# Segment sums of the attention loop with the one-hots stationary, in two halves of the partitions, and gathers gated by a free buffer alone

### Which function is being tuned?

```python
score = K[src_idx] * Q[dst_idx] * (1.0 / np.sqrt(D_HEAD)) * E
score = jnp.exp(jnp.clip(jnp.sum(score, axis=-1, keepdims=True), -5.0, 5.0))
msg = V[src_idx] * score
wV = jax.ops.segment_sum(msg, dst_idx, num_segments=N)
Z = jax.ops.segment_sum(score, dst_idx, num_segments=N)
h_attn = (wV / (Z + 1e-06)).reshape(N, D_MODEL)
```

### What does the change do?

The sums' operands change places: the one-hots [128, 64] of a tile are now stationary, and the moving operand is a tile's 128 messages with its 8 exponentials behind them, 136 columns. Even tiles accumulate in partitions 0 to 63 of PSUM, odd tiles in 64 to 127. ScalarE therefore writes the exponentials once per head, no longer spread over the 16 features. The sums come out with nodes on the partitions, so ScalarE copies them to SBUF (the 8 sums of exponentials spread over 128 columns), and TensorE multiplies the copies with a [128, 64] matrix of two identities, which adds the halves and turns the result; VectorE's addition waits for that. GpSimd's wait for the turned one-hots is taken out; its wait for a free buffer stays.

```diff
@@ -1546,12 +1546,16 @@
                 OHT = sb("l2_onehot_t", [P, 2, 4, P])
                 PR = sb("l2_products", [P, TILES, D])
                 SC = sb("l2_scores", [P, 2, 3, TILES * HEADS])
-                EXM = sb("l2_exp_scores_messages", [P, 2, 2, TILES, D])
-                EX, MSG = EXM[:, 0, :, :, :], EXM[:, 1, :, :, :]
+                MC = D + HEADS
+                MEB = sb("l2_messages_exps", [P, NP])
+                ME = MEB[:, 0:2 * TILES * MC].rearrange("p (q t c) -> p q t c", q=2, t=TILES)
+                MSG, EX = ME[:, :, :, 0:D], ME[:, :, :, D:MC]
+                TS = sb("l2_window_sums", [P, 2, 2 * D])
+                FOLD = sb("l2_fold", [P, W])
 
 
                 KVR = BAS.rearrange("p a h e -> p (a h e)").rearrange("p (b d) -> p b d", d=2 * D)
-                QR = EXM.rearrange("p a q t d -> p (a q t d)")[:, 0:NP]
+                QR = MEB[:]
                 RS = sb("l2_inv_std", [P, NB])
                 c_pe, c_act, c_dve, _, inv = centre("ln2", HT, QR, RS)
                 QR = QR.rearrange("p (b d) -> p b d", d=D)
@@ -1566,13 +1570,14 @@
                 BLW = sb("w3_lo_weighted", [P, SL, TB, P])
 
                 T_PS, IOTA, Q_PS, S_PS, B_PS = ps[0], ps[1], big_ps[:, 2:4, :], [ps[4], ps[5]], [ps[6], ps[7]]
-                E_AT = 2 * W
+                E_AT, BACK = MC, 4 * W
 
                 a_set, a_iota, a_exz = sem("l2_bases"), sem("l2_iota"), sem("l2_exps_z")
                 a_g, a_qw = pair("l2_kv_in", NS), pair("l2_q_in", NS)
-                a_oh, a_t, a_oht, a_q, a_pr, a_sc, a_ex, a_msg, a_sum, a_add = (
+                a_oh, a_t, a_oht, a_q, a_pr, a_sc, a_ex, a_msg, a_sum, a_ts, a_back, a_add = (
                     sem(f"l2_{s}") for s in ("onehots", "turned", "turned_read", "q_picked", "products_made", "score_steps", "exps",
-                                             "messages_made", "summed", "added"))
+                                             "messages_made", "summed", "sums_copied", "sums_turned", "added"))
+                a_fold = sem("l2_fold_made")
 
                 def rows(i):
 
@@ -1627,8 +1632,6 @@
                             if g >= NS:
                                 pool.wait_ge(a_msg, g - NS + 1)
 
-                            if g >= 1:
-                                pool.wait_ge(a_t, g)
                             for t in range(TILES):
                                 pool.indirect_dma_start(
                                     out=KV[:, k, t, :], out_offset=None, in_=t_kv,
@@ -1650,8 +1653,16 @@
                             if g >= 2:
                                 act.wait_ge(a_add, g - 1)
                             nc.scalar.activation(S_PS[g % 2][:, E_AT:E_AT + TILES * HEADS], SC[:, g % 2, 2, :], ACT.Exp).then_inc(a_ex, 1)
-                            nc.scalar.activation(EX[:, g % 2, :, :].rearrange("p t (h d) -> p (t h) d", d=DH),
-                                                 SC[:, g % 2, 2, :, None].to_broadcast([P, TILES * HEADS, DH]), ACT.Exp).then_inc(a_exz, 1)
+                            nc.scalar.activation(EX[:, g % 2, :, :], SC[:, g % 2, 2, :].rearrange("p (t h) -> p t h", h=HEADS),
+                                                 ACT.Exp).then_inc(a_exz, 1)
+
+                        def sums_out(g):
+                            act.wait_ge(a_sum, g + 1)
+                            if g >= 2:
+                                act.wait_ge(a_back, g - 1)
+                            nc.scalar.copy(TS[:, g % 2, 0:D], S_PS[g % 2][:, 0:D])
+                            nc.scalar.copy(TS[:, g % 2, D:2 * D].rearrange("p (h d) -> p h d", d=DH),
+                                           S_PS[g % 2][:, D:MC, None].to_broadcast([P, HEADS, DH])).then_inc(a_ts, 1)
 
                         def weights(j):
                             act.wait_ge(b_lb, j + 1)
@@ -1681,6 +1692,8 @@
                         nc.scalar.copy(IOTA[:, 0:BLK * NB], iota400[:, 0:BLK * NB]).then_inc(a_iota, 1)
                         turned(0)
                         for g in range(NR):
+                            if g:
+                                sums_out(g - 1)
                             if g + 1 < NR:
                                 turned(g + 1)
                             weights(2 * g)
@@ -1689,6 +1702,7 @@
                                 columns(2 * g - 1)
                             weights(2 * g + 1)
                             columns(2 * g)
+                        sums_out(NR - 1)
                         columns(NBK - 1)
                         used = NBK % 8 * BLK
                         nc.scalar.activation(BAS[:, 0, :, used:P], iota400[:, None, 0:P - used].to_broadcast([P, NB, P - used]), ACT.Copy,
@@ -1721,15 +1735,16 @@
                         def add(g):
                             b = dve.value_load(basei[0:1, g:g + 1], min_val=0, max_val=LAST)
                             s = S_PS[g % 2]
-                            dve.wait_ge(a_sum, g + 1)
+                            dve.wait_ge(a_back, g + 1)
                             if g:
                                 dve.wait_ge(a_add, g)
                             else:
                                 dve.wait_ge(q_z, 1)
-                            V.tensor_tensor(ACZ[:, :, bass.ds(b, W)], ACZ[:, :, bass.ds(b, W)], s[:, 0:2 * W].rearrange("p (z w) -> p z w", z=2),
+                            V.tensor_tensor(ACZ[:, :, bass.ds(b, W)], ACZ[:, :, bass.ds(b, W)], s[:, BACK:BACK + 2 * W].rearrange("p (z w) -> p z w", z=2),
                                             ALU.add).then_inc(a_add, 1)
 
                         V.tensor_scalar(basef[:], base0[:], float(LAST), None, ALU.min).then_inc(a_set, 1)
+                        V.tensor_tensor(FOLD[:], ident[:, 0:W], ident[:, W:2 * W], ALU.add).then_inc(a_fold, 1)
                         dve.wait_ge(a_set, 1)
                         V.tensor_copy(basei[:], basef[:]).then_inc(a_set, 1)
                         c_dve(dve)
@@ -1802,12 +1817,22 @@
                             pe.wait_ge(a_msg, g + 1)
                             if g >= 2:
                                 pe.wait_ge(a_add, g - 1)
-                            for t in range(TILES):
-                                nc.tensor.matmul(s[:, 0:W], MSG[:, g % 2, t, :], OH[:, g % 3, t, :], start=(t == 0), stop=(t == TILES - 1))
                             pe.wait_ge(a_exz, g + 1)
                             for t in range(TILES):
-                                last = nc.tensor.matmul(s[:, W:2 * W], EX[:, g % 2, t, :], OH[:, g % 3, t, :], start=(t == 0), stop=(t == TILES - 1))
+                                a = t % 2 * W
+                                last = nc.tensor.matmul(s[a:a + W, 0:MC], OH[:, g % 3, t, :], ME[:, g % 2, t, :],
+                                                        start=(t < 2), stop=(t >= TILES - 2), skip_group_check=True)
                             last.then_inc(a_sum, 1)
+
+                        def back(g):
+
+                            s, q = S_PS[g % 2], g % 2
+                            if g == 0:
+                                pe.wait_ge(a_fold, 1)
+                            pe.wait_ge(a_ts, g + 1)
+                            nc.tensor.matmul(s[:, BACK:BACK + W], TS[:, q, 0:D], FOLD[:], start=True, stop=True)
+                            nc.tensor.matmul(s[:, BACK + W:BACK + 2 * W], TS[:, q, D:2 * D], FOLD[:],
+                                             start=True, stop=True).then_inc(a_back, 1)
 
                         def block_(j):
                             pe.wait_ge(b_oh, j + 1)
@@ -1840,11 +1865,13 @@
                                 turn(g + 1)
                             if g:
                                 block_(2 * g - 1)
+                                back(g - 1)
                             if g + 1 < NR:
                                 pick(g + 1)
                             block_(2 * g)
                             sums(g)
                         block_(NBK - 1)
+                        back(NR - 1)
                 retire()
```

### What does the profiler show before the change?

The page is one execution under the profiler, slowest core; times in us unless marked ns, Lnnn a source line. Parts: engine busy times, 40 slices in busy tenths (PEclk is TensorE's granted clock), DMA queues, the critical chain, the costliest instruction groups (busy, mean ns, idle before and its releaser), DMA issues. The chain is left out here.

```text
span 2785.5 us, 39241 instructions
## 1 busy us (share of the span) xinstructions
PE 2364.9 (85%) x13967; PEld 1935.9 (69%) x13968; DVE 1637.5 (59%) x3602; ACT 1225.8 (44%) x2932; POOL 808.6 (29%) x848
## 2 busy tenths in 40 slices
PE   6999999899999988777878787788777878786799
PEld 5999999445454678667777777777777777775444
DVE  5999999000000299856766676677666667664300
ACT  4999999000000188533434443443444434433400
POOL 3000000000000000035656665666555556550000
PEclk7999999899999999977888887888887888877799
DMA  4345445887878185243334334334334334432386
GB/s 103 114 145 165 148 150 152 298 275 272 283 264 299 42 154 118 50 122 105 110 105 132 111 113 129 111 107 138 107 107 129 108 107 124 119 103 63 114 287 198
DMA packets 450138, 409.29 MB, mean 147 GB/s; under 512 B 198650, under 2 KB 346980, under 8 KB 449930
## 3 DMA queue, kind: packets, MB, share of 16 engines
q1 hardware_dynamic: 406116, 298.75, 35.2%
q0 software_dynamic: 38656, 106.27, 12.9%
q10 hardware_dynamic: 5158, 1.61, 0.3%
HBM read 275.48 MB, written 110.58 MB: 139 GB/s over the span
## 5 line engine op out<-in xcount | busy, mean ns | idle before, releaser
L1633 POOL DMA_INDIRECT l_kv_rows<-rows_kv,src_i x784 | 780.6, 996 | 549.8 <-issue 220.4
L1818 PE MATMUL psum<-w_onehot,w_lo_weighted 128*128 128x225 f32 (+4 forms) x1960 | 456.0, 384 | 74.3 <-issue 73.5
L1818 PEld LDWEIGHTS psum<-w_onehot,w_lo_weighted 128*128 128x128 f32 x1960 | 408.6, 239 | 131.6 <-issue 112.2
L1086 PE MATMUL psum<-l_dense_in,l_h_rows 128*128 128x512 f32 (+1 forms) x870 | 349.5, 548 | 0.0
L744 PE MATMUL psum<-w_onehot,w_lo_weighted 128*128 128x225 f32 (+4 forms) x1960 | 340.4, 320 | 4.6 <-DVE w_onehot L717 4.6
L1717 DVE TENSOR_SCALAR w_onehot<-psum,blk_key 128x225 f32<-128x225 f32 (+4 forms) x980 | 338.1, 387 | 0.0
L744 PEld LDWEIGHTS psum<-w_onehot,w_lo_weighted 128*128 128x128 f32 x1960 | 320.1, 191 | 8.0 <-DVE w_onehot L717 4.6
L1661 ACT ACTIVATE w_lo_weighted<-w_lo,blk_w 128x128 f32<-128x128 bf16 x980 | 307.7, 393 | 0.0
L1809 PE MATMUL psum<-l_onehot,l_exp_scores_messages 128*128 128x64 f32 x1568 | 222.1, 286 | 99.7 <-issue 99.2
L764 ACT ACTIVATE w_lo_weighted<-w_lo,blk_w 128x128 f32<-128x128 bf16 x882 | 273.8, 397 | 21.8 <-DVE w_lo L710 20.5
L1809 PEld LDWEIGHTS psum<-l_onehot,l_exp_scores_messages 128*128 128x128 f32 x1568 | 207.1, 205 | 99.0 <-issue 98.8
(11 more groups left out here) (282 smaller groups left out, 3052.3 us busy)
## 6 DMA issues: line engine op xcount, KB each, us to landing
l_dense_in<-dense_w SPq DMA_DIRECT2D x105, 1280.0 KB, 6.4
dense_w<-w_columns SPq DMA_DIRECT2D x25, 1600.0 KB
dense_w<-w_columns SPq DMA_DIRECT2D x12, 3200.0 KB, 12.8
counts<-w_count_columns SPq DMA_DIRECT2D x25, 800.0 KB
l_dense_in_early<-dense_w SPq DMA_DIRECT2D x15, 1280.0 KB, 6.5
l_kv_rows<-rows_kv,src_i POOLq DMA_INDIRECT x784
l_q_window<-rows_q SPq DMA_DIRECT2D x196, 32.0 KB
rows_kv<-w_columns SPq DMA_DIRECT2D x5, 640.0 KB
```

The costliest lines, as they stand in the source:

```text
L1086: last = nc.tensor.matmul(ps[i % 4][:, 0:w], HR[:, l % 2, h, :], slot(u)[:, h % HS, 0:w], start=(h == 0), stop=(h == NB - 1 and not own), ...
L1633: pool.indirect_dma_start(out=KV[:, k, t, :], out_offset=None, in_=t_kv, in_offset=bass.IndirectOffsetOnAxis(ap=srcI[:, g, t:t + 1], axis= ...
L1818: last = nc.tensor.matmul(B_PS[j % 2][:, a:a + n], BLW[:, j % SL, t, :], BOH[:, j % SL, o:o + n], start=(t == 0), stop=(t == TB - 1), skip ...
```

### What were the times without the change?

| | before |
|---|---|
| median of 3 runs | 2503.36 us (2500.68 to 2509.64) |
| span of the profiled execution | 2785.5 us |
| PE busy | 2364.9 us (85%) |
| PEld busy | 1935.9 us (69%) |
| DVE busy | 1637.5 us (59%) |
| ACT busy | 1225.8 us (44%) |
| POOL busy | 808.6 us (29%) |

### What was expected?

The prediction took TensorE to pace the attention loop at about 1,021 us, close above a gather floor of 996 us; winning that distance, about 25 us, gave 2478 us, with 2440 to 2512 us eight times in ten.

### Did it help?

The edit cost 0.51% of the run time.

The changed kernel takes 2515.87 us (median of 9 runs, 2509.85 to 2524.82), the kernel before 2502.41 us (9 runs, 2498.95 to 2509.64). The ratio is 1.0051, 95% interval 1.0033 to 1.0069. The span of the profiled execution after is 2508.1 us. The execution of before that was profiled first, with its span of 2785.5 us, was disturbed, so that its waits aren't those of a timed run; the first experiment traces that kernel again.

A forecast was written before the change was run, and what follows sets the result against it.

The forecast's parts named there:

- TensorE as a pace that gives way to the gathers: Attention loop: TensorE saves 0.5 to 1.5 us a group, then the loop leans on the gathers; about 25 us won.
- The floor's size: GpSimd in the attention loop: 784 gathers at 0.946 us median plus 0.32 us issue; floor put at 996 us.
- The prediction's own figure for the whole loop: Timed attention loop before the change: nearer 1,021 us, 10.4 us a group, taking the profile's 282 us excess to lie there.
- its sum for the gathers: GpSimd's own work in the attention loop: 10.1 us a group by median, 10.6 by mean; some 990 to 1,036 us.
- The waits read as causes: Attention loop: gathers' 131.9 us wait goes; addition already waits 106.1 us; TensorE's "issue" gaps crowd into the matmuls.
- The feared other side: VectorE's addition waits for sums, copy, next block, turning back; 0.3 us more a group gives 2533 us; slower overall 0.15.
- priced the new passes: TensorE's new sums: 16 passes of 136 columns, at the blocks' price by column, take some 3.2 us a group.

The follow-up runs named there:

- the first experiment: The kernel before, unchanged, traced a second time; one run took 2506.27 us, span 2504.5 us.

### Why was the prediction wrong?

The forecast was 2478 us (2440 to 2512), faster with 0.63; the kernel takes 2515.87 us, outside the range and on the slower side.

**TensorE as a pace that gives way to the gathers.** The prediction took the loop of before for one that TensorE paced, 10.4 us a group, close above a floor of gathers, and so expected 25 us. That step failed. In a second, undisturbed trace of the kernel before, with a span of 2504.5 us, GpSimd issues 784 gathers one behind the other from 1210.5 to 2238.2 us, waits 0.6 us in all for the turned one-hots, and VectorE waits 143.4 us for gathered rows. The loop sat on that floor already. TensorE's sums shrank from 4.3 to 2.0 us a group, 227 us over the loop, and none of it was on the path.

**The floor's size.** The floor of the gathers was put at 996 us, close to 784 gathers at the median duration. The mean is what counts when they run one behind the other: 1.003 us busy and 0.30 us of gap, 1.303 us times 784, give 1,022 us, and the changed kernel's gathers start over 1209.0 to 2233.1 us. The prediction's own figure for the whole loop, 1,021 us, was this floor; with the mean duration its sum for the gathers gave 1,036 us, which leaves no gain.

**The waits read as causes.** The 131.9 us in which gathers waited for one-hots, the 106.1 us in which the addition waited for sums, and TensorE's "issue" gaps within the loop belonged to the one disturbed execution, whose span of 2785.5 us was 282 us longer than a timed run. The undisturbed trace has 0.6 and 4.9 us of these two waits. With the gathers' wait taken out alone, the kernel takes 2504.52 us against 2505.32, ratio 1.0002: nothing.

**The feared other side.** The addition's longer chain over copy, next block and turning back did not cost: its only wait is 3.7 us, in the last group, and from the first gather to ScalarE's last operation the loop took 1045.7 us, where the second trace of before has 1052.2. The kernel did become slower, to which the prediction gave 0.15, but in a way that it didn't name.

**What made it slower.** The main cause of the +0.5% lies behind the loop: TensorE begins two later stages 5.6 and 5.8 us later (10.07 us after ScalarE's last work where it was 4.50; 11.59 us after VectorE's where it was 5.84), 11.3 us together, where the medians differ by 13.5 us. In both places it is a conditional branch over code that isn't needed: the first takes 5.98 us where it took 0.44, the second 5.73 us where it took 0.22, and in each long one the trace shows a packet of 16,384 bytes of instructions, in the short ones none. The loss follows TensorE's list of instructions, which became 2349 shorter, and not what the new sums do. The kernel before, with its old sums and 211 instructions added to that list, takes 2516.29 us (ratio 1.0048) and has both long branches. The changed kernel with the list filled up to its old length takes 2507.22 us against 2507.07 (ratio 1.0003). With 45 instructions added, which puts the later code back to its old place in a block of 256 instructions (2349 is 9 times 256 and 45), the second gap falls from 22.7 to 16.8 us and the time to 2511.19 us.

The Trainium skill, "Runtime: NRT & Kernel Launch", section "Instruction fetch mechanics", says that instructions come in blocks of 16 KiB fetched in sequence, and that a taken branch to a target outside the blocks at hand waits for a fetch. The traces agree on the block (1.80 MB in 110 fetches, 16.4 KB each) and on the wait, which cost 5.5 us a branch here.

**Left open.** The second gap follows the place of the code in every run. The first doesn't: it appeared when the old list was shifted, it stayed at 10.6 us in the changed kernel with the full list, and in the disturbed trace of the unchanged kernel the same branch took 4.63 us. What decides whether its block is fetched ahead isn't known. Nor is it shown why the changed kernel with the full list is as fast as before although its first gap is long: in its trace the loop up to ScalarE's last operation was 3.1 us shorter (1049.1 us where it was 1052.2), and the interval of the ratio, 0.9988 to 1.0019, leaves room for 4.8 us more.

### What carries over to other kernels?

Before crediting an engine's relief, price every other engine's own list as count times mean plus gap: 784 gathers at 1.303 us were the loop after the change, as they were at 1.312 us before it. If a profiled span is far from the timed one (2785.5 against 2503 us here), its waits may not be those of the timed runs; the gathers' mean duration still was close (996 ns there, 1008 ns in the second trace). And a loss of half a per cent after a rewrite of unrolled code can sit in the branches behind it: look at their durations, and pad the engine's list to its old length, before blaming the new operations.

### What did the runs show of the hardware that was not expected?

A conditional branch of TensorE is either short or several us long. In the nine traces of this kernel and its variants TensorE executes 99 of them. 61 took at most 0.44 us, and no packet of 16,384 bytes of instructions fell into one; 38 took 3.35 to 6.95 us, each with such a packet that landed 1.3 to 1.6 us before the branch ended.

A gather that GpSimd starts while VectorE runs the compare with two 16-bit inputs in SBUF is mostly stretched: in the changed kernel 126 of 137 such gathers took over 1 us, and all 784 took 786.5 us. With one of the compare's inputs read from PSUM, as f32, they took 742.5 us, the longest 1.07 us instead of 1.69, and the kernel 2467.59 us, 1.5% under the kernel before. The Trainium skill, "SBUF — State Buffer", section "SBUF: two separate sides", calls the port pair that VectorE and GpSimd share an exclusive lock, which a VectorE operation in a two-port mode, or one with two SBUF inputs (only against a GpSimd operation that reads SBUF), takes for the whole instruction if it starts first. The trace agrees: a gather begun 0.19 us into the 0.82 us compare ended 0.82 us after it, and of 137 gathers that had begun before the compare 1 took over 1 us. Which of the two kinds this compare is, these runs don't tell apart.

The sums in two halves of the partitions took 117.7 us for 1568 passes of 136 columns, 75 ns a pass, where passes of 64 columns over the full width had taken 419.3 us for 3136, 134 ns. The forecast had priced the new passes at some 200 ns by their columns. The weight loads fell too, from 127 ns each (398.4 us for 3136) to 59 ns (92.4 us for 1568); whether the halves, the narrower weights or both made the passes quicker, no run tells apart.
